# A graph network kernel: one small load moved to another queue, held loads, and new instruction lists for its two ends

## The diff under test

The mask's load moves from ScalarE's queue to SyncE's, right behind W_qkv, and SyncE waits until W_qkv has landed before it issues W1, W2, x and the loads behind them. Some setting-up results get other PSUM banks. The lists of `head` have a new order on all four engines. In place of the three last calls of `group`, each engine gets one list `tail()` that holds the first half of the last item and the second halves of the last two in a new order. The diff, cut:

```diff
@@ -281,7 +281,7 @@
 
         SET_MASK, SET_W1, SET_W2T, SET_CM, SET_BW, SET_WK, SET_W3, SET_WJ = 1, 2, 3, 4, 5, 6, 7, 8
         COPY_MASK, COPY_W2T, COPY_BW = 2, 3, 4
-        bank_w2T, bank_mask, bank_w1, bank_cm, bank_bw, bank_wk01, bank_wk2, bank_w3, bank_wj = 3, 5, (3, 7), 3, 1, 4, 7, (5, 6), 4
+        bank_w2T, bank_mask, bank_w1, bank_cm, bank_bw, bank_wk01, bank_wk2, bank_w3, bank_wj = 5, 4, (2, 1), 3, 4, 0, 7, (2, 3), 4
         QK_DONE, V_DONE = DC, 2 * DC
         splits.append((wout_raw[:], wout[0][:], wout[1][:], MIX, (ld_wout, 16)))
         WOUT_DONE = len(splits)
@@ -341,8 +341,10 @@
         def _(sp):
             sp.dma_start(wqkv_raw[:].rearrange("p c h t d -> p c (h t d)"),
                          W_qkv.rearrange("(c p) n -> p c n", p=P)).then_inc(ld_wqkv, 16)
+            sp.dma_start(mask8[:], nodemask).then_inc(ld_mask, 16)
             sp.dma_start(adj_in[:], ag[:, 0:G, :]).then_inc(a_in, 16)
             sp.dma_start(mask_bc8[:], mask_rows[0:1, :].rearrange("a n -> (a n)").partition_broadcast(P)).then_inc(m_in, 16)
+            sp.wait_ge(ld_wqkv, 16)
             sp.dma_start(w1_raw[:], W1.rearrange("(c p) n -> p c n", p=P)).then_inc(ld_w1, 16)
             sp.dma_start(w2_raw[:], W2.rearrange("(c p) n -> p c n", p=P)).then_inc(ld_w2, 16)
             sp.dma_start(xin[:], xg[:, 0:G, :]).then_inc(x_in, 16)
@@ -751,88 +753,154 @@
                     ax_(s, 0)
                     ax_(s, 1)
 
+            def tail():
+                qk_(ITERS - 1, 3)
+                h_(ITERS - 2, 0)
+                h_(ITERS - 2, 1)
...
+                AT_(ITERS - 1)
+                after(pe, dve_y0, 2, ITERS - 1, 2)
+                T3_(ITERS - 2, 0)
+                ax_(ITERS - 1, 0)
+                T3_(ITERS - 2, 1)
+                ax_(ITERS - 1, 1)
+                h_(ITERS - 1, 0)
+                h_(ITERS - 1, 1)
+                hT_(ITERS - 1, 0)
+                hT_(ITERS - 1, 1)
+                hw_(ITERS - 1, 0)
+                hw_(ITERS - 1, 1)
+                y1_(ITERS - 1, 0)
+                y1_(ITERS - 1, 1)
+                xT2_(ITERS - 1)
+                Z_(ITERS - 1, 0)
+                si_(ITERS - 1, 0)
+                Z_(ITERS - 1, 1)
+                si_(ITERS - 1, 1)
+                T1_(ITERS - 1, 0)
+                T1_(ITERS - 1, 1)
+                T2_(ITERS - 1, 0)
+                xT3_(ITERS - 1, 0)
+                T2_(ITERS - 1, 1)
+                Z3_(ITERS - 1, 0)
+                xT3_(ITERS - 1, 1)
+                Z3_(ITERS - 1, 1)
+                T3_(ITERS - 1, 0)
+                T3_(ITERS - 1, 1)
+
             def head():
 
                 mask_column()
-                w1_transposes()
                 pe.wait_ge(set_lo, 2)
                 qk_(0, 0)
                 qk_(0, 1)
+                pe.wait_ge(act_qk, 1)
+                w1_transposes()
+                pe.wait_ge(act_qk, 2)
+                w2_transposes()
                 qk_(0, 2)
-                pe.wait_ge(set_hi, 4)
-                pe.wait_ge(set_lo, 4)
+                gamma_row()
+                qk_(0, 3)
+                pe.wait_ge(set_lo, 7)
+                S_(0, 0)
+                S_(0, 1)
                 v_(0, 0)
-                qk_(0, 3)
-                pe.wait_ge(set_hi, 6)
-                pe.wait_ge(set_lo, 6)
-                w2_transposes()
-                S_(0, 0)
-                pe.wait_ge(set_lo, 7)
-                S_(0, 1)
-                gamma_row()
+                beta_row()
                 v_(0, 1)
-                pe.wait_ge(act_exp, 1)
-                beta_row()
+                pe.wait_ge(act_exp, 2)
+                PT_(0, 0)
                 pe.wait_ge(act_exp, 4)
+                pe.wait_ge(act_v, 1)
                 column_sums()
-                PT_(0, 0)
-                pe.wait_ge(set_copy, 4)
+                PV_(0, 0)
                 qk_(1, 0)
-                qk_(1, 1)
-                PV_(0, 0)
                 pe.wait_ge(act_qk, 5)
+                pe.wait_ge(set_wkc, 2)
                 PT_(0, 1)
                 W_(0, 0)
                 PV_(0, 1)
+                qk_(1, 1)
                 w3_transposes()
-                pe.wait_ge(dve_y0, 1)
-                gate_sums()
+                pe.wait_ge(set_wkc, 4)
                 W_(0, 1)
                 AT_(0)
-                pe.wait_ge(set_wjc, 1)
                 qk_(1, 2)
+                qk_(1, 3)
                 ax_(0, 0)
-                pe.wait_ge(set_lo, 12)
-                qk_(1, 3)
+                pe.wait_ge(act_qk, 7)
+                gate_sums()
                 ax_(0, 1)
                 h_(0, 0)
                 h_(0, 1)
                 S_(1, 0)
                 hT_(0, 0)
+                S_(1, 1)
...
@@ -844,16 +912,13 @@
             head()
             with pe.Fori(2, ITERS - 1) as s:
                 group(s)
-            group(ITERS - 1)
-            group(ITERS)
-            group(ITERS + 1)
+            tail()
 
         @block.scalar
         def _(act):
 
             for k in range(QB):
                 act.dma_start(xblk[k * Q:(k + 1) * Q], x_block(0, k)).then_inc(xb_in, 16)
-            act.dma_start(mask8[:], nodemask).then_inc(ld_mask, 16)
...
+            def tail():
...
+                xT2_(ITERS - 1)
+                x2_(ITERS - 1, 0)
+                after(act, dve_sj, 2, ITERS - 1, 1)
+                Z2_(ITERS - 1, 0)
+                Z1_(ITERS - 1, 0)
+                E_(ITERS - 1, 0)
+                al_(ITERS - 1, 0)
+                after(act, dve_sj, 2, ITERS - 1, 2)
+                Z2_(ITERS - 1, 1)
+                E_(ITERS - 1, 1)
+                Z1_(ITERS - 1, 1)
+                al_(ITERS - 1, 1)
+                Y_(ITERS - 1, 0)
+                x2_(ITERS - 1, 1)
+                Y_(ITERS - 1, 1)
+                aT_(ITERS - 1)
+                xT3_(ITERS - 1, 0)
+                xT3_(ITERS - 1, 1)
+                Z3_(ITERS - 1, 0)
+                x3_(ITERS - 1, 0)
+                Z3_(ITERS - 1, 1)
+                x3_(ITERS - 1, 1)
+                out_(ITERS - 1, 0)
+                out_(ITERS - 1, 1)
+
             def head():
 
                 high(0)
                 high(1)
-                xT0_(0)
+                gate_(0)
                 mask_copy()
                 high(2)
+                xT0_(0)
+                high(3)
                 qk_(0, 0)
-                high(3)
+                qk_(0, 1)
+                w2T_copy()
                 high(4)
-                qk_(0, 1)
-                qk_(0, 2)
                 high(5)
                 high(6)
-                w3_mean(0, 0)
+                qk_(0, 2)
                 mask_(0)
                 qk_(0, 3)
-                v_(0, 0)
-                gate_(0)
-                w2T_copy()
-                carry(0)
-                w3_mean(0, 1)
                 exp_(0, 0)
                 high(7)
+                v_(0, 0)
                 exp_(0, 1)
-                xT0_(1)
-                high(8)
-                bw_copy()
-                w3_mean(1, 0)
-                high(9)
-                w3_mean(1, 1)
-                high(10)
                 v_(0, 1)
                 PT_(0, 0)
+                xT0_(1)
+                w3_mean(0, 0)
+                w3_mean(0, 1)
+                high(8)
...
+            def tail():
...
+                hb_(ITERS - 1, 0)
+                hb_(ITERS - 1, 1)
+                bnh_(ITERS - 1, 0)
+                mvh_(ITERS - 1, 0)
+                hT_(ITERS - 1, 0)
+                bnh_(ITERS - 1, 1)
+                hT_(ITERS - 1, 1)
+                mvh_(ITERS - 1, 1)
+                hw_(ITERS - 1, 0)
+                hw_(ITERS - 1, 1)
+                y1_(ITERS - 1, 0)
+                y1_(ITERS - 1, 1)
+                bn1_(ITERS - 1, 0)
+                mv1_(ITERS - 1, 0)
+                bn1_(ITERS - 1, 1)
+                xT2_(ITERS - 1)
+                Z_(ITERS - 1, 0)
+                z2_(ITERS - 1, 0)
+                mv1_(ITERS - 1, 1)
+                gmax_(ITERS - 1, 0)
+                al_(ITERS - 1, 0)
+                Z_(ITERS - 1, 1)
+                degb0_(ITERS - 1)
+                z0_(ITERS - 1, 0)
+                all_(ITERS - 1, 0)
+                z2_(ITERS - 1, 1)
+                gmax_(ITERS - 1, 1)
+                al_(ITERS - 1, 1)
+                den_(ITERS - 1, 0)
+                after(dve, act_Z1, 2, ITERS - 1, 2)
+                z0_(ITERS - 1, 1)
+                rden_(ITERS - 1, 0)
+                all_(ITERS - 1, 1)
+                degb_(ITERS - 1)
+                Y_(ITERS - 1, 0)
...
             def head():
 
+                low(0)
                 mask_rows_f32()
-                low(0)
                 xT_(0)
                 low(1)
                 xT0_(0)
                 low(2)
-                mcol_(0)
                 low(3)
                 low(4)
                 low(5)
+                mcol_(0)
                 low(6)
+                xT_(1)
+                centre(0)
```

(395 more changed lines are left out.)

116 lines of the change are left out of this document (47 added, 69 removed).

## The program it belongs to

```python
x = _layernorm(x + _L0_gnn_ref(x, nodemask, adj, adj, W_qkv, W_out, b_out))   # attention, 8 heads of 64:
    # attn = 0.33*softmax(q k^T, masked) + 0.33*adj + 0.33*exp(-adj);  out = (attn v) W_out + b_out
x = _layernorm(x + _L1_gnn_ref(x, adj, W1, b1, gamma, beta, W2, b2))          # hypergraph convolution, 256 -> 512 -> 256
x = _layernorm(x + _L2_gnn_ref(x, adj, Wv, bv, aw, ab, Wk, bk))               # gated diffusion:
    # transition = adj*exp(leaky_relu(sj + si + ab)), rows divided by their sums;  sum of (transition^k x) Wk[k], k = 0..2
x = _layernorm(x + _L3_gnn_ref(x, adj, W3))                                   # relu([x, mean of neighbours] W3^T)
```

## The kernel as it stood

| what | value |
|---|---|
| median of three runs | 1255.99 us |
| profiled execution: its own time, its span | 1253.9 us, 1252.1 us |
| TensorE busy | 1214.1 us (97%) |
| VectorE, ScalarE, GpSimd busy | 1095.7 (88%), 956.0 (76%), 487.9 us (39%) |
| DMA: 0-10, 10-20, 20-30 us | 210, 307, 208 GB/s |
| W_qkv (1536 KB), from issue at 0.74 us to landing | 7.2 us |
| x blocks of item 0 (4 x 64 KB), from issue to landing, median | 14.0 us |
| mask, from issue at 7.00 us to landing | 12.2 us |
| x blocks of item 1, issued from | 23.12 us |

### Profiler output for the unedited kernel

The page is one execution under the profiler, slowest core; times in us unless marked ns, Lnnn a source line. Parts: engine busy times, 40 slices in busy tenths (PEclk is TensorE's granted clock), DMA queues, the critical chain, the costliest instruction groups (busy, mean ns, idle before and its releaser), DMA issues.

```text
span 1252.1 us, 32829 instructions
## 1 busy us (share of the span) xinstructions
PE 1214.1 (97%) x9397; PEld 1083.7 (87%) x9397; DVE 1095.7 (88%) x3452; ACT 956.0 (76%) x2783; POOL 487.9 (39%) x1138
## 2 busy tenths in 40 slices
PE   3999999999999999999999999999999999999995
PEld 3888899898889898889898989998889989888974
DVE  2889898999898989998989999899989899989885
ACT  3877877877877777877787887787787787787763
POOL 2633444333444333343433343423344433344432
PEclk9999999999999999999999999999999999999998
DMA  8201111011111111112011111101111101111000
GB/s 232 45 19 32 40 39 29 20 36 30 39 39 38 19 29 30 39 39 39 21 26 32 37 39 39 25 22 36 33 39 39 28 19 38 31 39 30 17 10 9
DMA packets 145702, 45.13 MB, mean 36 GB/s; under 512 B 109584, under 2 KB 144528, under 8 KB 145680
## 3 DMA queue, kind: packets, MB, share of 16 engines
q1 hardware_dynamic: 143248, 44.07, 15.2%
q0 software_dynamic: 240, 0.53, 0.2%
q10 hardware_dynamic: 2192, 0.27, 0.1%
HBM read 36.45 MB, written 8.39 MB: 36 GB/s over the span
## 4 chain that ended last, share of the span: by engine, by line
PE 95%; ACT 2%; DVE 1%; DMA 1%; issue 1%; ACTq 0%; POOL 0%; POOLq 0%; DVEq 0%
PE PS L426 16%; PE PS L427 15%; PE PS L430 15%; PE PS L558 5%; PE PS L505 5%; PE PS L506 5%; PE PS L509 5%; PE PS L548 4%; PE PS L539 4%; PE PS L593 3%; PE PS L577 2%; PE PS L607 2%; PE PS L531 2%; PE PS L620 1%; PE PS L613 1%; PE PS L524 1%
## 5 line engine op out<-in xcount | busy, mean ns | idle before, releaser
L1939 POOL TENSOR_TENSOR rs<-mv,eps_c 128x1 f32<-128x1 f32 x256 | 56.0, 219 | 574.1 <-DVE mv L1295 574.1
L1945 POOL TENSOR_TENSOR rs<-rs,mhalf 128x1 f32<-128x1 f32 x320 | 176.7, 552 | 25.3
L941 ACT ACTIVATE prob<-PS,neg_max 128x128 f32<-128x128 f32 x512 | 180.2, 385 | 1.0 <-DVE neg_max L1371 0.9
L1384 DVE SCALAR_TENSOR_TENSOR prob<-prob,rl,gate 128x128 f32<-128x128 f32 x512 | 145.5, 345 | 3.3
L505 PE MATMUL PS<-xT_hi,wqk_hi 128*128 128x256 f32 x512 | 142.1, 299 | 0.5 <-DVE wqk_lo L1278 0.5
L506 PE MATMUL PS<-xT_hi,wqk_lo 128*128 128x256 f32 x512 | 134.6, 284 | 0.0
L941 ACT ACTIVATION_READ_ACCUMULATOR prob<-PS,neg_max 128x1 f32 x512 | 114.9, 224 | 0.0
L509 PE MATMUL PS<-xT_lo,wqk_hi 128*128 128x256 f32 x512 | 103.2, 283 | 0.0
L505 PEld LDWEIGHTS PS<-xT_hi,wqk_hi 128*128 128x128 f32 x512 | 99.4, 194 | 1.0 <-DVE wqk_lo L1278 0.9
L506 PEld LDWEIGHTS PS<-xT_hi,wqk_lo 128*128 128x128 f32 x512 | 98.6, 193 | 0.0
L1952 POOL TENSOR_SCALAR rs<-mv,rs 128x1 f32<-128x1 f32 x256 | 72.8, 284 | 52.7 <-POOL rs L1945 52.7
(11 more groups left out here) (227 smaller groups left out, 4224.9 us busy)
## 6 DMA issues: line engine op xcount, KB each, us to landing
xin<-in_x_dram SPq DMA_DIRECT2D x32, 256.0 KB, 2.8
out_dram<-xout SPq DMA_DIRECT2D x32, 256.0 KB, 2.2
xblk<-in_x_dram SPq DMA_DIRECT2D x124, 64.0 KB, 2.4
adj_in<-in_adj_dram SPq DMA_DIRECT2D x32, 128.0 KB, 2.1
wrow<-in_adj_dram SPq DMA_DIRECT2D x32, 128.0 KB, 4.5
ablk<-in_adj_dram SPq DMA_DIRECT2D x128, 32.0 KB, 1.9
wqkv_raw<-in_L_gnn_W_qkv_dram SPq DMA_DIRECT2D x1, 1536.0 KB, 7.2
w_raw<-in_L_gnn_W_dram SPq DMA_DIRECT2D x3, 512.0 KB, 13.0
```

The source lines that it names most:

```text
L941: last = act.activation(prob[:, t, h, :], PS[:, bank, k * P:(k + 1) * P], ACT.Exp, bias=neg_max[:, t, h:h + 1], accum_out=row_sum[:, t, h: ...
L1384: dve.scalar_tensor_tensor(prob[:, t, h, :], prob[:, t, h, :], rl[:, t, h:h + 1], gate[:, t], ALU.mult, ALU.add).then_inc(dve_attn, 1)
L1945: return pool.tensor_tensor(rs[:, n, g, 1:2], rs[:, n, g, 0:1], mhalf[:], ALU.pow)
```

## On the chip

New time over old: 0.9962, so close to no change.

The changed kernel takes 1250.56 us (median of five runs, 1250.37 to 1253.68) against 1255.99 us. The ratio to the kernel before is 0.9962, with a 95% interval of 0.9951 to 0.9973: 5.4 us less.

The account below looks back on a forecast made before the run. TensorE was taken to bound the kernel from 50 us on, so only the two ends could give time: head 5.4 plus tail 2.5, 7.9 us off 1255.99, about 1248 us, range 1241.5 to 1254.

Parts of the forecast that it names:

- The start of the head: Before the first projection: without the mask wait, x blocks at about 12 us and first projection near 14 us, 8.4 us earlier.
- the x blocks last of the three: Head loads: with the mask on SyncE's queue, x blocks arrive after mask and W_qkv, at about 12 us.
- The W1 transposes: Head, TensorE: formerly hidden in the wait, they now lie between projections and cost 1.97 us, leaving 6.4 us.
- the head's sum: Head: 8.4 us earlier start, less 1.97 us for W1 transposes and 1 us for the second x transpose, gives 5.4 us.
- The wait for the second x blocks: Head, VectorE: second x transpose now precedes the first maxima, its blocks come no earlier; 1 us taken off.
- The end: Last group's chain between engines: first gate transpose moved ahead and two graphs interleaved, shortening it by some 2.5 us.
- The named step: End: first gate transpose put ahead of the second graph's Z; with interleaving the graphs, some 2.5 us.
- The idle time forecast to stay: Last 32 us: TensorE idles 5.3 and 8.0 us as the chain hops between engines; the hops themselves stay.
- The strongest way to slower: Head: held loads bring second x blocks, wout split or Wk some 12 us later, blocking VectorE; about 1260 us; slower 0.06.

## Looking back

### Why the prediction was right in its total and wrong in its head

**The outcome.** The change took 5.4 us off 1255.99 us, where 7.9 us were forecast (1248 us, range 1241.5 to 1254). Its main cause is the hold: SyncE issues W1 and the loads behind it only after W_qkv has landed, and the first x blocks, on ScalarE's queue, come earlier: the last of them landed at 15.7 us, at 20.4 us without the hold, and at 18.9 us in the trace before. The loads alone, on the kernel before, gave 6.8 us (1257.04 to 1250.20 us). The new lists for the end alone gave 2.5 us (1255.44 to 1252.90 us). With the hold alone left out of the change, 3 us of the gain went (the ratio rose from 0.9962 to 0.9986). The new lists for the head took back some 4 us: with them left out, loads and end together gave 8.9 us (1255.41 to 1246.55 us).

**The start of the head: mechanism right, size off.** The prediction had the mask's transfer out of the way, the x blocks last of the three, and a gap made for them by the hold. All three are there. But it put the x blocks at 12 us and the first projection at 14 us; they came at 15.7 and 17.6 us. The earlier start is 4.8 us and not 8.4. Of it 3.26 us are the earlier landing of the last x block (15.67 and not 18.93 us), and 1.57 us come from the mask, for which VectorE no longer waits (before, it reached the landed x blocks at 20.50 us). The mask's move does not bring the x blocks earlier: with it and without the hold, they landed at 20.4 us and the first projection ran at 22.27 us, where it had run at 22.35 us. The hold without the mask's move was not run.

**The W1 transposes: right in kind, half in size.** They were priced at 1.97 us, their duration in the old place. Behind two projections they took 1.03 us, of which 0.87 us passed before the next operation started.

**What failed: the head's sum took the new lists as neutral but for two terms.** It took off the W1 transposes and 1 us for the second x transpose, 3 us in all, and let the rest of the earlier start through, 5.4 us. Under the old end the loads and the new head lists gave none of it (1255.88 us against 1255.44 us). The way from the first projection to item 2's scores took 76.5 to 77.5 us in the four traces with the old lists and 82.0 to 85.1 us in the six with the new ones. Between two traces that differ in the head lists and their banks alone it grew from 76.5 to 83.5 us, 7.0 us, of which 1.2 us comes back by an earlier first projection. Rows place 4.6 us of it. The first two projections took 4.87 us against 3.57 us (1.3 us). With W1 transposes ahead of them they took 3.57 to 4.53 us in four traces, and without them 4.87 to 5.29 us in six; that the transposes are the cause is not shown by a run. The W1 transposes took 0.87 us of TensorE's time between projections. And from 20 to 100 us TensorE stood idle for 4.0 us against 1.5 us (2.4 us), waiting for exponentials, a copy of the second item's projection and low parts. The other 2.4 us have no row of their own.

**The wait for the second x blocks was named, and small.** VectorE waited 1.3 and 2.5 us for them in the two traces of the changed kernel, where 1 us was taken off. Moving that transpose behind the first maxima brought item 2's scores 1.5 us earlier in the trace, and the kernel took 1250.48 us, not told apart from the changed kernel by its interval. Which other order of the new lists costs what was not tried line by line, nor the banks apart from the lists.

**The end: right where it was measured alone.** 2.5 us were forecast and 2.5 us measured (interval 1.4 to 3.6 us) when the new end was put into the kernel before. The named step is visible: TensorE's waits for the transposed transition fell from 3.9 to 1.0 us, and all its listed waits over the end from 9.1 to 7.2 us. The idle time forecast to stay did stay, 12.4 us of the last 32 us against 13.2 us.

**The total: in range partly by luck.** The parts do not add up: the new end alone gave 2.5 us, the loads with the new head lists nothing, and all together 5.4 us. Beside the new head the new end was thus worth some 5 us (a ratio of 1.0003 without it and 0.9962 with it), twice its forecast, while the head fell short of its own. TensorE's granted clock goes with this. Its mean over an execution was 0.994 or less in 34 of 63 executions that had the old end and in 2 of 49 that had the new one. In one series of the kernel before, executions with such a mean took 1257 us and the others 1255 us (medians). That the new end gains the rest by sparing these falls is not shown: where the clock fell was traced for one execution with the new head and the old end (0.50 from 1204 to 1206 us).

**The strongest way to slower** was a held load that brings the head's weights too late. It did not happen: W1 landed only 2.4 us later (16.9 us with the loads alone, 14.5 us before), and with the loads alone the way from the first projection to item 2's scores was 76.9 us, 77.45 us before.

### What to carry to other kernels

A load that the first operation needs lands earlier when later loads are kept off the queues: here holding W1 and what follows until the first weights had landed, together with the mask's move, brought the first projection 3.8 to 5.1 us forward in three traces and cost nothing later that the traces show. When a change moves loads and reorders instruction lists at once, time them apart; a list made for one start of the data can be the loss that hides the gain of the other part. A set-up operation that fills an engine's wait for data is free only as far as the wait reaches: the W1 transposes cost nothing in the kernel before, where 0.54 us of the wait was left behind them; with the loads changed they held the first projection back by 1.2 us, and behind two projections they took 0.87 us.

### What the runs showed of the hardware

- One and the same head started up to 2.3 us apart in two executions (first projection at 22.35 and 24.63 us), by the landing of the mask, a transfer of 8 KB, right behind the last x block on ScalarE's queue (the block at 18.9 and 21.2 us, the mask at 19.2 and 21.5 us).
- Early projection products took 0.41 us each and later ones 0.28 us, though the granted clock is listed as 1.00 in both stretches. After W1 transposes from 16.84 us on, the short ones begin at 19.88 us; after transposes from 16.92 us on in another kernel, at 21.09 us; with nothing on TensorE in the 5.5 us before the first projection at 17.24 us, at 21.63 us.
- The granted clock fell to 0.50, the level of 1.2 GHz, from 39.6 us on in one trace of the changed kernel, after 2 us in which TensorE was busy for 0.56 us; of the 10 us before the fall it had been busy for 8.42 us. In the second trace it was busy for 1.10 us of the same 2 us and for 8.05 us of the 10 us before 40 us, and the clock did not fall.
